# Rotation matmuls after the fillers, output blocks alternating with W0 blocks, and one bias product for symmetric heads

## What was changed

Four things. `rot_q` moves to the end of the second piece, after the value or output filler, and `rotate_q` in the chunks with four pieces a unit from piece 1 to piece 2. In the first two chunks attend (and its eviction) moves from the first piece to the second. After each of the last 16 output blocks one or two W0 blocks run (24 in all, of the first FFN pass), with their loads and GELUs in that order. For a symmetric head, Wrq and Wrk are arranged so that its Rk and Rq rows lie in neighbouring 32-row strips; SP copies the 64 rows swapped, by two DMAs, into a buffer whose other half is zero, and one bias product over these paired rows takes the place of two.

```diff
@@ scores @@
-                    z = z_at(z_first(n)) + so
-                    mm = e.matmul(bank, ar[:, z:z + 128], ar[:, RSK_O + c * S + x:RSK_O + c * S + y],
-                                  start=False, stop=(h >= SYM))
-                if h < SYM:
-                    z = z_at(z_first(n) + 1) + so
-                    mm = e.matmul(bank, ar[:, z:z + 128], ar[:, RSQ_O + c * S + x:RSQ_O + c * S + y],
+                    z = z_at(n) + so
+                    mm = e.matmul(bank, ar[:, z:z + 128], ar[:, rk_at(h) + x:rk_at(h) + y],
                                   start=False, stop=True)
@@ sync_program @@
+        for n in range(NN):
+            h = n % H
+            if h < SYM:
+                e.wait_ge(s_zm, 2 if n < H else 4)
+                if z_before(n) is not None:
+                    e.wait_ge(s_sc, first_piece[2 * z_before(n) + 2])
+                a, o = h % 2 * 64, rk_at(h) + n // H * 512
+                for to, at in ((a, a + 32), (a + 32, a)):
+                    e.dma_start(ar[to:to + 32, z_at(n):z_at(n) + 512],
+                                ar[at:at + 32, o:o + 512]).then_inc(s_zd[h % 2], 16)
@@ vector_program @@
                 if k == 1 and len(cut) == 4:
                     scale_row(u - 1, 1)
-                    if pr == 1 and n + 2 < NN:
-                        rotate_q(n + 2)
+                if k == 2 and pr == 1 and n + 2 < NN:
+                    rotate_q(n + 2)
@@ scalar_program @@
-                if k == len(cut) - 2 and u >= LAG:
+                if k == max(len(cut) - 2, 1) and u >= LAG:
                     evict_av(u - LAG)
@@ tensor_program @@
-                if k % 2 == 0 and u >= LAG:
+                if u >= LAG and (k % 2 == 0 if half == 2 else k == 1):
                     attend(u - LAG, k // 2, half)
                 if n + 2 < NN and pr == 0 and k == half:
                     sum_q(n + 2)
-                if n + 2 < NN and pr == 1 and k == (0 if half == 2 else 1):
-                    rot_q(n + 2)
...
                 if pr == 1 and n >= O_LAG and hi:
                     output(n - O_LAG, lo, hi)
+                if n + 2 < NN and pr == 1 and k == 1:
+                    rot_q(n + 2)
...
+        j = 2
         for o in range(48, 64):
             output(o)
+            for _ in range(1 + o % 2):
+                expand(0, j)
+                j += 1
         for p in range(2):
...
-            for j in range(2 * (1 - p), 64):
+            for j in range(26 * (1 - p), 64):
                 expand(p, j)
@@ gpsimd_program @@
-        store_y1(47)
+        ffn, used = CBS, 2
         for o in range(48, 64):
             load(k)
             k += 1
-            store_y1(o)
-        for n in range(CBS, 256):
+            while ffn < CBS + used:
+                ffn_load(ffn)
+                ffn += 1
+            store_y1(o - 1)
+            used += 1 + o % 2
+        store_y1(63)
+        for n in range(ffn, 256):
             ffn_load(n)
```

More of the change, by code:

```diff
@@ L95, in build @@
     d_mask = nc.dram_tensor("maskbuf", [128, 128], BF16, kind="ExternalInput").ap()
-    d_gs = nc.dram_tensor("gs2", [128, 3], F32, kind="ExternalInput").ap()
+    d_gs = nc.dram_tensor("gs2", [128, 4], F32, kind="ExternalInput").ap()
     d_hm = nc.dram_tensor("headmask", [128, 4], F32, kind="ExternalInput").ap()
@@ L150, in build @@
     hmS = EC(nc.sbuf_tensor("hmS", [128, 4], F32))
-    gsS = EC(nc.sbuf_tensor("gsS", [128, 4], F32))
+    gsS = EC(nc.sbuf_tensor("gsS", [128, 6], F32))
     b0S = EC(nc.sbuf_tensor("b0S", [128, 64], F32))
@@ L212, in build @@
     s_z = sem("head_rows_ready")
+    s_zm = sem("pair_rows_cleared")
+    s_zd = [sem("even_pair_rows_copied"), sem("odd_pair_rows_copied")]
     s_sc = sem("score_piece_done")
@@ L331, in v_bank, with z_at, z_before, rk_at @@
         return ps[tt % 4] if tt < 4 else ps[6]
[L333 to L343, removed]
+    def z_at(n):
+        h = n % H
+        return (AT_O + 14336 if n < H else WB_O + 6144) + (h % 2 + (0 if h < SYM else 2)) * 512
+    def z_before(n):
+        h = n % H
+        if h % HG >= 2 and h not in (4, 5):
+            return n - 2
+        return n - H + (2 if h < SYM else 6) if n >= 2 * H else None
+    def rk_at(h):
+        if h < SYM:
+            return RSQ_O if h < 2 else RSK_O
+        return RSK_O + h // 4 * S
     def o_bank(o):
@@ L392, in sync_program @@
             e.dma_start(d_xsp[c, :, :], xnT[:, c * NEC * 512:(c + 1) * NEC * 512]).then_inc(s_xsp, 16)
+        e.wait_ge(s_rev, 24)
+        for n in range(NN):
+            h = n % H
+            if h < SYM:
+                e.wait_ge(s_zm, 2 if n < H else 4)
[5 more added lines that the diff above has]
+                                ar[at:at + 32, o:o + 512]).then_inc(s_zd[h % 2], 16)
         def out_tile(n):
@@ L458, in vector_program @@
         e.wait_ge(s_const, 160)
-        e.tensor_scalar(gsS[:, 3:4], gsS[:, 0:1], 0.5, None, ALU.mult).then_inc(s_gs, 1)
+        e.tensor_scalar(gsS[:, 4:6], gsS[:, 0:4:3], 0.5, None, ALU.mult).then_inc(s_gs, 1)
         e.tensor_scalar(qnwS[:, 1:2], qnwS[:, 0:1], INV_SQRT_D, None, ALU.mult).then_inc(s_qw, 1)
@@ L647, in scalar_program @@
         e.dma_start(cstS[:, :], d_cst[:, :]).then_inc(s_cst, 16)
-        for dst, csrc in ((qnwS[:, 0:1], d_qnw), (knwS, d_knw), (gsS[:, 0:3], d_gs), (hmS, d_hm), (b0S, d_b0), (b1S, d_b1),
+        for dst, csrc in ((qnwS[:, 0:1], d_qnw), (knwS, d_knw), (gsS[:, 0:4], d_gs), (hmS, d_hm), (b0S, d_b0), (b1S, d_b1),
                           (rotmS, d_rotm), (identS, d_ident), (onesmS, d_onesm), (maskS, d_mask)):
@@ L690, in scalar_program @@
                     e.wait_ge(s_kr, 10 * c + s + 1)
-                    if i < 3:
-                        ro = RSQ_O + i * S + c * 512
+                    ro = (RSQ_O if i < 3 else RSK_O) + i % 3 * S + c * 512
+                    if i in (1, 2):
                         e.activation(ar[:, ro:ro + 512], ps[(10 * c + s) % 4][:, :], AF.Copy).then_inc(s_rev, 1)
                     else:
-                        ro = RSK_O + (i - 3) * S + c * 512
-                        gcol = 3 if i == 3 else i - 3
+                        gcol = {0: 4, 3: 5}.get(i, i - 3)
                         e.activation(ar[:, ro:ro + 512], ps[(10 * c + s) % 4][:, :], AF.Identity,
@@ L814, in scalar_program @@
         evict_av(2 * NN - 1)
+        j = 2
         for o in range(48, 64):
             evict_y1(o)
+            for _ in range(1 + o % 2):
+                for half in range(2):
+                    gelu(0, j, half)
+                j += 1
         for p in range(2):
-            for j in range(2 * (1 - p), 64):
+            for j in range(26 * (1 - p), 64):
                 for half in range(2):
@@ L945, in scores @@
             n, sc, h = u // 2, u // 32, u // 2 % 16
-            g, c = h // 4, h // 4
+            g = h // 4
             last = b == row_len(u, r)
@@ L952, in scores @@
             if h < HG and a == 0 and r == 0 and u % 2 == 0:
-                e.wait_ge(s_z, z_first(n + 1))
+                if h < SYM:
+                    e.wait_ge(s_zd[h % 2], 32 * (sc * 2 + h // 2 + 1))
+                else:
+                    e.wait_ge(s_z, sc * (HG - SYM) + h - SYM + 1)
             for x in range(a, b, 512):
@@ L1158, in gpsimd_program, with clear_pairs @@
         tables(5)
+        def clear_pairs(n):
+            for j in range(2):
+                rows = slice(64 * (1 - j), 64 * (1 - j) + 64)
+                e.memset(ar[rows, z_at(n + j):z_at(n + j) + 512], 0.0).then_inc(s_zm, 1)
         def head_rows(n):
[L1162 to L1171, removed]
+            h = n % H
+            if z_before(n) is not None:
+                e.wait_ge(s_sc, first_piece[2 * z_before(n) + 2])
+            o = RSQ_O + h // 4 * S + n // H * 512
+            e.tensor_scalar(ar[:, z_at(n):z_at(n) + 512], ar[:, o:o + 512], hmS[:, h % 4:h % 4 + 1], None,
+                            ALU.mult).then_inc(s_z, 1)
+        clear_pairs(0)
+        load(11)
         e.wait_ge(s_rev, 24)
-        head_rows(0)
-        load(11)
         k = 12
         for n in range(NN):
-            if n + 1 < NN and (n + 1) % H < HG:
+            if n == 13:
+                e.wait_ge(s_vmm, NT)
+                clear_pairs(H)
+            if SYM <= (n + 1) % H < HG:
                 head_rows(n + 1)
@@ L1204, in gpsimd_program @@
             if n == 1:
+                store_y1(46)
                 load(k)
                 k += 1
-                store_y1(46)
-        store_y1(47)
+        ffn, used = CBS, 2
         for o in range(48, 64):
@@ L1241, in _host_inputs @@
         np.ascontiguousarray(L0_attn_Wv.T).reshape(4, 4, 128, 512).transpose(2, 0, 1, 3))
-    base["wrq"] = _colblocks(np.ascontiguousarray(L0_attn_Wrq.T), 3)
-    base["wrk"] = _colblocks(np.ascontiguousarray(L0_attn_Wrk.T), 3)
+    wrq, wrk = np.array(L0_attn_Wrq.T), np.array(L0_attn_Wrk.T)
+    pairs = np.stack([wrk[:, :128].reshape(E, SYM, 32), wrq[:, :128].reshape(E, SYM, 32)], axis=2)
```

(12 more changed lines are left out.)

## The program it belongs to

```python
xn = _layernorm(x)
q, k, v = xn @ Wq.T, xn @ Wk.T, xn @ Wv.T      # 16 heads of q, 4 of k and v, D = 128
q, k = rope(rms_norm(q)), rope(rms_norm(k))
Rq, Rk = xn @ Wrq.T, xn @ Wrk.T                # 12 heads of R = 32
bias = einsum('bhsr,bhtr->bhst', Rq, Rk)
sym = (bias[:, :4] + bias[:, :4].transpose(0, 1, 3, 2)) * 0.5
bias = concat([sym, bias[:, 4:]]) * graph_scale   # heads 12 to 15 have none
attn = softmax(causal(q @ k.T / sqrt(D) + bias)) @ v
ffn = gelu(xn @ W0.T + bias0) @ W1.T + bias1      # 8192 hidden
return x + attn @ Wo.T + ffn
```

## Baseline

| what | value |
|---|---|
| median of 3 runs | 3244.2 us |
| lowest of 3 runs | 3243.65 us |
| the profiled execution | 3244.19 us, span 3242.6 us (slowest core, 3228.0 to 3242.6) |
| PE / DVE / ACT / POOL busy | 3017.9 / 947.3 / 1044.0 / 357.7 us |
| PE busy, 200 to 380 us | 150.63 of 180 us |
| PE busy, 380 to 680 us | 260.41 of 300 us |
| PE busy, 680 to 1010 us | 286.60 of 330 us |
| PE busy, 1010 to 1340 us | 294.11 of 330 us |
| PE busy, 1402.8 to 1476.9 us | 59.08 of 74.10 us |
| PE busy, 1500 to 2100 us | 600 of 600 us |
| PE L926 (rotation) waits for DVE L509 | 45.0 us, 35 times |
| PE L921 (square sum) waits for ACT L712 | 13.8 us, 20 times |
| PE L1000 (transposes) waits for ACT L758, 380 to 680 us | 19.8 us, 15 times |
| PE L958 (scores) waits for ACT L791, 680 to 1010 us | 17.4 us, 16 times |

### Its profile

The page is one execution under the profiler, slowest core; times in us unless marked ns, Lnnn a source line. Parts: engine busy times, 40 slices in busy tenths (PEclk is TensorE's granted clock), DMA queues, the critical chain, the costliest instruction groups (busy, mean ns, idle before and its releaser), DMA issues.

```text
span 3242.6 us, 45294 instructions; the slowest of 8 cores (3228.0 to 3242.6 us)
## 1 busy us (share of the span) xinstructions
PE 3017.9 (93%) x16416; PEld 1483.8 (46%) x16416; DVE 947.3 (29%) x1938; ACT 1044.0 (32%) x1898; POOL 357.7 (11%) x546
## 2 busy tenths in 40 slices
PE   5998789898888988789999999999999999999999
PEld 2444445455444555434444444444444444444444
DVE  5523455567777777700000001111100000011111
ACT  4534566666666677721121210000011212100000
POOL 1012122121102111021000000000000000000000
PEclk9999999999999999999999999999999999999999
DMA  9352234443332322286444456666755555566663
GB/s 197 98 111 40 42 54 82 80 72 58 60 62 49 56 48 53 48 139 106 78 77 74 77 93 122 122 122 121 167 91 78 76 76 77 94 124 123 126 119 74
DMA packets 95014, 289.37 MB, mean 89 GB/s; under 512 B 12624, under 2 KB 22864, under 8 KB 92240
## 3 DMA queue, kind: packets, MB, share of 16 engines
q0 software_dynamic: 62688, 219.18, 42.3%
q1 hardware_dynamic: 30528, 67.12, 7.1%
q10 hardware_dynamic: 1584, 0.18, 0.0%
HBM read 467.85 MB, written 29.36 MB: 153 GB/s over the span
## 4 chain that ended last, share of the span: by engine, by line
PE 78%; DVE 8%; issue 5%; ACT 5%; DMA 3%; DVEq 0%; ACTq 0%; SPq 0%; POOL 0%; POOLq 0%
PE sc L1013 27%; PE ps L1088 26%; PE ps L910 7%; PE ps L940 4%; DVE statS L577 3%; PE sc L862 3%; PE ps L1000 2%; PE ps L983 2%; PE sc L958 2%; PE sc L965 1%; PE ps L895 1%; DMA ar<-wo 1%; DMA ar<-x 1%; ACT tmp L719 1%; DVE tmp L509 1%
## 5 line engine op out<-in xcount | busy, mean ns | idle before, releaser
L1013 PE MATMUL sc<-xnT 128*128 128x512 bf16 x4096 | 887.4, 380 | 4.6 <-DMA xnT<-xsp 4.6
L1088 PE MATMUL ps<-ar,xnT 128*128 128x512 bf16 x4096 | 884.4, 379 | 0.0
L1013 PEld LDWEIGHTS sc<-xnT 128*128 128x128 bf16 x4096 | 401.1, 98 | 489.0 <-issue 8.3
L1088 PEld LDWEIGHTS ps<-ar,xnT 128*128 128x128 bf16 x4096 | 400.8, 98 | 483.3
L620 DVE SCALAR_TENSOR_TENSOR tmp<-ps,b1S,tmp 128x512 f32<-128x512 f32 x64 | 48.0, 751 | 1744.6 <-PE ps L1088 1744.6
L765 ACT ACTIVATE ar<-sc,b0S 128x512 bf16<-128x512 f32 x256 | 175.9, 687 | 1152.9 <-PE sc L1013 1152.9
L577 DVE TENSOR_REDUCE statS<-sc 128x1 f32<-128x1024 f32 (+7 forms) x384 | 348.1, 911 | 294.4 <-PE sc L965 153.6
L1122 POOL DMA_DIRECT2D xnT<-w x256 | 135.1, 528 | 1593.4 <-PE sc L1013 809.1
L940 PE MATMUL ps<-ar 128*128 128x512 bf16 x1024 | 250.0, 383 | 20.2 <-DMA ar<-wo 12.9
L910 PE MATMUL ps<-xnT,ar 128*128 128x512 bf16 x1024 | 243.0, 387 | 4.1 <-ACT tmp L738 2.0
L958 PE MATMUL sc<-ar 128*128 128x512 bf16 (+3 forms) x640 | 212.4, 348 | 31.9 <-ACT xnT L791 18.6
(11 more groups left out here) (90 smaller groups left out, 2036.5 us busy)
## 6 DMA issues: line engine op xcount, KB each, us to landing
xnT<-w POOLq DMA_DIRECT2D x256, 512.0 KB, 6.3
ar<-wq POOLq DMA_DIRECT2D x64, 512.0 KB, 6.7
ar<-wo POOLq DMA_DIRECT2D x64, 512.0 KB, 6.4
ar<-x SPq DMA_DIRECT2D x16, 1024.0 KB, 8.2
tmp<-xT SPq DMA_DIRECT2D x64, 256.0 KB, 7.3
outT<-tmp SPq DMA_DIRECT2D x64, 256.0 KB, 3.2
y1sp<-tmp POOLq DMA_DIRECT2D x64, 128.0 KB, 6.8
tmp<-y1sp SPq DMA_DIRECT2D x64, 128.0 KB, 7.1
```

The lines of the kernel that those rows point to most:

```text
L1013: mm = e.matmul(ps[g % 4], cring(w)[:, ec * 128:(ec + 1) * 128], xnT[:, xn(ec, (2 + half) * 512):xn(ec, (2 + half) * 512) + 512], start=(e ...
L1088: mm = e.matmul(ps[4 + (n + half) % 4], cring(w)[:, i * 128:(i + 1) * 128], ar[:, ncb * 1024 + half * 512:ncb * 1024 + (half + 1) * 512], ...
```

## A guess before measuring

The second half is a solid TensorE stream, so only attention and the last 16 output blocks can move: 16 + 10 + 12 + 4 + 4 - 10 = 36 us, 3244 - 36 = 3208. Predicted 3210 us, 3190 to 3230.

## Measured

Run time went down by 1.5%.

The changed kernel takes 3193.79 us (median of 8 runs, 3190.76 to 3196.93). Its ratio to the kernel before is 0.9846, 95% interval 0.9833 to 0.986: about 50 us less.

The account below looks back on a forecast made before the run.

Parts of the forecast that it names:

- the last 16 output blocks: Output tail: of 18.6 us, mostly Wo loads, 16 were to go, as alternation gives each load two W0 blocks' cover.
- the paired bias product: Symmetric heads: of about 29 us TensorE time, about 10 gained; 1.0 us each in last chunk, 0.7 and 0.45 before.
- the move of attend: First chunk: fills the wait before the square sum, 4 us gained; second: lengthens the wait for ScalarE's eviction, 10 us lost.
- VectorE's order in the third and fourth chunk: Rotation product after a score maximum lets the next head's scores start earlier: 12 us in the third chunk, 4 in the last.
- The rotation matmul behind its filler: Most of the 45.0 us of waits before the rotation stays: the filler uses the same PSUM bank and scaled Q.

## Review

### Why the prediction was right and wrong

The prediction was 3210 us, from gains of 36 us. The time fell by 50 us, to 3193.8: the direction and most terms held, the time is within the 3190 to 3230 that was given, and the sum was 14 us short.

**The main cause of the 50 us is two waits that left TensorE's path: the last output blocks no longer wait for their weight loads (17.2 us), and TensorE no longer waits behind an exp that VectorE's order held up (18.4 us: 11.5 in the third chunk, where the scores waited for it, and 6.9 in the fourth, where the chain shows the Q projection waiting for an eviction behind it).** Each was shown by making that part of the change alone and reading the same stretch. The rest is a rotation matmul that now runs inside another wait (6.2 us) and the paired bias product (some 9 us: 0.9 in the second chunk, and 3.9 and 4.8 that the third and fourth lost beyond what VectorE's order gives alone), less some 4 us that the move of attend costs.

- *The last 16 output blocks.* The step said that they wait for their Wo loads, and that two W0 blocks between them (the kernel has one or two) give each load cover: 16 us. With this part alone the tail shrank by 17.2 us and no wait for a load was left. The step held (its 55.5 us for 256 matmuls at 0.216 should read 55.3). Of the 17.2 us a part was clock: before, TensorE had 9.69 us of idleness behind one load, and in the 20 us from 1420 the granted clock was 0.79, a mix of its two levels (1.2 and 2.4 GHz); after it is 1.00. The Trainium skill, "TensorE: Matmul & The Clock Gate", Part 1, says that "the default state is throttled, and activity releases the throttle"; the trace agrees, with 0.79 after the idleness and 1.00 without it.
- *VectorE's order in the third and fourth chunk.* The step said that the rotation product, moved from before a score maximum to behind it, lets the following exp and the next head's scores start earlier: 12 us and 4 us. With this order alone the chunks shrank by 11.5 and 6.9 us, while TensorE's own program was the same. The third chunk held, and the scores' wait of 17.4 us for the exp went. The fourth was mis-sized: its plain heads gave 0.66 us each. The scores' waits for an exp hardly changed there (7.9 us, now 7.8); what went, by the chain that ended last, is the Q projection's wait for ScalarE's eviction of the output block, 0.50 us long, which followed the late exp. The same page of the Trainium skill, in the table at its head, has VectorE and ScalarE as strict FIFOs; that a maximum waits behind a product which nobody needs yet agrees with the trace, where the product took 0.69 and 0.43 us in front of it.
- *The rotation matmul behind its filler.* The step said that the filler waits for the same scaled Q, so most of the 45 us stays. It held: with this move alone the waits for the scaled Q were 43.8 us, now in front of the V and output blocks. It missed a smaller gain of 4.9 us in the first chunk: the Q projection starts 1.0 us after the V block's end, when ScalarE has emptied their common bank, and the 0.21 us rotation now runs inside that time and not ahead of V. That is 0.21 of the 0.33 us that each head gained.

**The step that failed is the move of attend.** It was to gain 4 us in the first chunk (by filling the wait before the square sum) and to lose 10 us in the second (by adding its 0.77 us to the wait for ScalarE's eviction). Alone it gained nothing in the first chunk (+1.4 us): the wait before the square sum fell from 7.9 to 3.4 us, but the Q projection, no longer behind attend, now waited 5.6 us for the V bank. In the second chunk the first twelve heads lost nothing. The wait for ScalarE's eviction did grow, from 19.8 to 24.3 us, but I had counted only one of the head's two attends. The other one moved in front of the square sum, where TensorE would have waited for ScalarE anyway (that wait fell from 5.9 to 1.7 us), and paid for the first. What the second chunk lost was mostly clock, and only in the last four heads, which have no bias products and so the least work for TensorE:

```profile
620.00:640.00 20.00, 17.77 (x125) 10.23 (x124) 10.70 (x20) 12.52 (x22) 2.66 (x5) 1.00 0.43 70
640.00:646.00 6.00, 3.77 (x37) 2.56 (x36) 4.20 (x8) 5.42 (x10) 0.53 (x1) 1.00 0.79 137
```

These are busy times by stretch in the kernel before (TensorE's is the first after the length, the granted clock the third from the end); below is the changed kernel:

```profile
620.00:640.00 20.00, 15.42 (x118) 9.25 (x117) 11.57 (x21) 15.08 (x27) 2.13 (x4) 1.00 0.54 99
640.00:646.00 6.00, 6.00 (x30) 2.94 (x28) 1.51 (x2) 2.97 (x6) 0.00 (x0) 0.72 0.00 1
```

The clock fell to 0.72 of full in the 6 us from 640, and one output block took 4.95 us instead of 3.61. The lower busy time in the 20 us before it, 15.42 against 17.77, is no reason in itself, as these stretches cut the heads at different places. Another core of the kernel before was as little busy there and kept the full clock through both stretches:

```profile
620.00:640.00 20.00, 15.89 (x118) 9.29 (x118) 12.12 (x21) 15.51 (x28) 1.60 (x3) 1.00 0.49 86
640.00:646.00 6.00, 5.95 (x40) 3.44 (x40) 2.77 (x6) 3.23 (x6) 1.07 (x2) 1.00 0.36 44
```

With attend moved alone these heads lost 6.3 us; with the whole change but attend left in its place the clock stayed at full there and the kernel ran at 0.9824 of the time before, against 0.9846 with it. The traces put the price of the move at 3.9 us in the second chunk; the two intervals overlap, so the times alone do not prove it. These heads stood near the edge already: with the paired bias product alone, and attend where it was, the clock fell there as well (0.83 over the 10 us from 650), for 1.75 us in one head. The second chunk as a whole came out at +1.7 us where the prediction had 8 us lost (10 less 4 times 0.45), and this is 6.5 of the missing 14 us. Which idle time makes the clock fall in these heads was not tried and stays open.

**The paired bias product.** The step took 10 us of 29 from the difference between a symmetric and a plain head; its own figures, four heads each at 1.0, 0.7 and 0.45 us, add up to 8.6. Alone the paired product gave 5.4 us in the third and fourth chunk and lost 0.7 in the second, but with the falls of the clock just told, and one more in the fourth chunk on two of three cores. On the core without it each symmetric head of the fourth chunk gained 1.0 to 1.1 us, as the step had it, and the chunk 3.0 us. So the size held about where the clock stayed up. What the step left out is that the gain grows together with VectorE's order: in the second and third symmetric heads of the fourth chunk that order alone gave nothing, the pairing alone 1.00 us each at full clock, and both together 1.67. The reading that fits, though no run isolates it: with two bias products TensorE itself sets the pace there and the earlier exp helps nobody; with one, the chain through VectorE and ScalarE sets it, and the head gains the 0.66 us of a plain head as well. The fourth chunk lost 11.7 us where the prediction had 8: 2.9 of these 3.7 us are VectorE's order (6.9 for 4), the rest is the pairing beside it.

The rest of the shortfall is 1.2 us in the tail, 1.1 in the first chunk and 0.6 in the third; about 1 us lies outside these stretches.

### What to carry to other kernels

Before a wait is called won by reordering, look at what the instruction that now comes first waits for: if it shares the bank or the input, the wait moves with it. The gain may still be real, but it comes from what else the order decides: a product nobody needs yet that stood ahead of a maximum everybody waits for, or a short matmul that now runs inside another engine's eviction. When a piece of work moves behind a wait, count where every one of its copies goes, and look at the granted clock, on several cores, wherever the move changes TensorE's idle times. A busy time over a fixed stretch says little in a loop whose heads are about as long as the stretch: compare head with head. Where two stretches differ in time, a saving read from their difference can grow or shrink with another change that moves the limit to another engine.

### What the runs showed of the hardware that was not expected

A change that only moved 0.6 to 0.8 us of matmuls past a wait made the granted clock fall in a stretch of some 50 us that had been at full clock, on every core: a block of 16 matmuls went from 3.61 to 5.17 us. In the head shown, the idle time in front of the transposes had only grown from 1.77 to 2.08 us. One bias product fewer, alone, also brought a fall there, and yet the kernel with both that and all the rest of the change, but without the move of attend, kept the full clock.
